# Layer-1 attention of a gated two-layer block: where the second exp lands, and in which units the maxima run

## The chip, the cores and the metric

The kernel runs on one core of a Trainium2 chip. Times are microseconds of device time. TensorE, VectorE, ScalarE and GpSimd have a queue each and meet at semaphores that the kernel sets by hand; SyncE issues DMAs. A queue is worked in program order.

## The reference, cut to what matters

`x` is 32 batches of 56 rows of 128; `ctx_768` is 32 batches of 1500 rows of 96. Two layers follow one another, each a gated cross-attention of `x` over the context and a gated feed-forward. The change is in the attention of layer 1, which has 16 heads of 64:

```
q = (x @ Wq).reshape(B, Nq, h, dh)
k = (context @ Wk).reshape(B, Nk, h, dh)
v = (context @ Wv).reshape(B, Nk, h, dh)
scores = einsum('bqhd,bkhd->bhqk', q, k) * scale
attn = softmax(scores, axis=-1)
out = einsum('bhqk,bkhd->bqhd', attn, v).reshape(B, Nq, h * dh) @ Wo + bo
```

The query and key weights are folded ahead of the stage, so a score is a product of 96 numbers per head and row with the raw context row, and the value weights are applied after the stage. What the stage itself does per batch is: scores, less a per-row bound on the maximum, exp, and the product of the exps with the context.

## The kernel before, in words

**Units.** One batch of layer 1 is worked in 24 units, `u` = 0 to 23. Unit `u` is half `h = u // 12` of the heads (8 heads x 56 rows = 448 columns) against chunk `j = u % 12` of the context (125 of 1500 rows). `body_c` is written three times, once per engine: ScalarE L647, VectorE L970, TensorE L1424. Batch 0 and batch 31 stand by themselves, the 30 between are a loop of 15 turns with two batches each.

**One unit.** TensorE makes the scores with two products (`qk`, L1415 and L1416: a high and a low fp16 part) into PSUM bank `u % 3`. ScalarE reads the bank twice: the first exp gives the fp16 high part in SBUF (L655), the second, with the bias ln 65, gives 65 times the exp in fp32 and goes back into the same PSUM bank (L656). VectorE makes the low part from them (L976): second exp less 64 times the high part, as fp16. TensorE multiplies high and low part by the high and low part of the context chunk (`values_c`, L1420 and L1421) and adds up in PSUM bank 3 + `h`; this is the "value product" of the unit. In two units of a batch, the `FULL` ones (5 and 17), ScalarE makes one fp32 exp into SBUF (L653), VectorE makes no low part, and TensorE takes one fp32 product (L1445) with an fp32 copy of chunk 5.

**Order on TensorE.** Position `u` of a batch holds, in this order: the scores of unit `u + 3` (`LEAD` = 3), one maximum's product, at two positions the shift, the value product of unit `u`, and at positions 2, 4, 10 and 13 six transposes that fill a quarter of the next batch's context (`FILL_AT`, L1304). The scores of unit `u + 3` go into the bank of unit `u`, so they wait for the low part of unit `u`; after a `FULL` unit they wait for its exp.

**Maxima.** The bound on each row of the next batch's scores takes 21 products of 500 columns (L1392, banks 5 and 6 in turn), one per position from 6 on: positions 6 to 23 and 0 to 2 of the next batch (`AHEAD` = 6). VectorE reduces each one position later, at 7 to 23 and 0 to 3 (L957), behind the low part of that position. The product of maximum `n` waits for the reduction of `n - 2`. After the 12th and the 21st, VectorE takes the negated maximum over them (L963); TensorE transposes it into one row (the "shift", L1401, four transposes for each half, at positions 19 and 6) and VectorE writes that row under the queries (L967, at positions 20 and 7, behind the low part). The scores of units 0 and 12 wait for their row. The shift also waits until earlier fills have left the bank that it shares with them.

**ScalarE** copies each fill out at units 5, 7, 13 and 16 (L593) and each finished half out at 3 and 15 (L645). Its exp of unit `u` waits for the value product of unit `u - 4`, whose buffers it writes (4 of each kind).

**GpSimd** splits a batch's raw context into high and low fp16 parts in four passes (L437, L443) and copies one chunk in fp32 (L450). It reads and writes SBUF, and starts when the last value product of the batch two before has been made.

Of the kernel before, what the change touches and what calls it, by code (L numbers as in the profile page):

```python
# [7 lines left out]
def flamingo_two_layer_kernel(nc, a, out):  # L8
# [20 lines left out]
    ACT = mybir.ActivationFunctionType  # L29
# [4 lines left out]
    C1 = C + 1  # L34
# [4 lines left out]
    J = 12  # L39
    RING = 8  # L40
    KP = NK // J
    H, DH = 16, 64
    HH = H // 2
    HQ = HH * S
# [10 lines left out]
    NREC = 7  # L55
# [4 lines left out]
    SPLIT = 64.0  # L60
# [3 lines left out]
    MU = 3 * (2 * HQ // QT)  # L64
# [1 line left out]
    FILL_AT = (2, 4, 10, 13)  # L66
    FILL_EVAC = (5, 7, 13, 16)
    LEAD = 3
    AHEAD = 6
    REDUCE_AT = AHEAD + 1  # L70
    SHIFT_AT = (19, 6)
    ROW_AT = (20, 7)
    ORDER = [NP] + list(range(NP))
    UN = 2 * J
    FULL_J = 5
    FULL = (FULL_J, J + FULL_J)
    NS = UN - len(FULL)
    NATW = C1 + 1
# [2 lines left out]
    with ctx:  # L81
# [6 lines left out]
        def wait(eng, s, value):  # L88

            if not isinstance(value, int) or value > 0:  # L90
                eng.wait_ge(s, value)


        ps = ctx.enter_context(nc.psum_tensor("ps", [128, 8, 512], fp32))
# [32 lines left out]
        P = [carve(HQ, rows=KP) for _ in range(4)]  # L127
# [118 lines left out]
        s = {n: sem("s_" + n) for n in names}  # L246
# [36 lines left out]
        def cols_of(g):  # L283

            return slice(g * GT, g * GT + GT) if isinstance(g, int) else bass.ds(g * GT, GT)

        def split_units(u):

            return u - sum(f < u for f in FULL)
# [223 lines left out]
        def _(eng):  # L513
# [133 lines left out]
            def body_c(b, k, first, last):  # L647
                for u in range(UN):
                    slot = u % 4
                    eng.wait_ge(s["qkC"], UN * b + u + 1)  # L650
                    wait(eng, s["pvC"], UN * b + u - 3)
                    if u in FULL:
                        eng.activation(P[u // J][:, :], ps[0:KP, u % 3, 0:HQ], ACT.Exp).then_inc(s["expC"], 1)  # L653
                    else:
                        eng.activation(P_hi[slot][:, :], ps[0:KP, u % 3, 0:HQ], ACT.Exp).then_inc(s["exhC"], 1)  # L655
                        eng.activation(ps[0:KP, u % 3, 0:HQ], ps[0:KP, u % 3, 0:HQ], ACT.Exp,  # L656
                                       bias=math.log(WHOLE)).then_inc(s["expC"], 1)
                    if u == LEAD and not first:
                        u_evac(b - 1, 1)
                    if u == J + LEAD:  # L660
                        u_evac(b, 0)
                    if u in FILL_EVAC and not last:
                        q = FILL_EVAC.index(u)
                        eng.wait_ge(s["fillC"], 4 * (b + 1) + q + 1)
                        fill_evac_c(q, 1 - k)
# [49 lines left out]
        def _(eng):  # L715
# [170 lines left out]
            def invert(span, ready, sig, steps=range(NREC)):  # L886

                v, parts = recip[:, span[0]:span[1]], parts_of(span)
                for n in steps:
                    if n == 0:  # L890
                        ins = eng.memset(parts, 0.0)
                    elif n == 1:
                        eng.wait_ge(ready, 16)
                        ins = eng.reciprocal(v, v)
                    else:
                        eng.wait_ge(sig, n)
                        if n % 2 == 0:
                            ins = eng.tensor_copy(truncated(parts[:, n // 2 - 1, :]), v)
                        else:
                            ins = eng.tensor_tensor(v, v, parts[:, n // 2 - 1, :], ALU.subtract)  # L900
                    ins.then_inc(sig, 1)
# [49 lines left out]
            def maximum(b, k, n):  # L951

                t, c = n // 3, n % 3
                if n == 0:
                    wait(eng, s["negC"], 2 * b)
                eng.wait_ge(s["maxC"], MU * b + n + 1)
                eng.tensor_reduce(mx[:, t, c:c + 1], ps[0:QT, 5 + (n + k) % 2, 0:KC], AX.X, ALU.max)\  # L957
                   .then_inc(s["redC"], 1)
                if n in (MU0 - 1, MU - 1):
                    ts = slice(0, MU0 // 3) if n < MU0 else slice(MU0 // 3, MU // 3)  # L960
                    eng.wait_ge(s["redC"], MU * b + n + 1)
                    wait(eng, s["mtC"], 2 * b)
                    eng.tensor_reduce(mneg[:, ts], mx[:, ts, :], AX.X, ALU.max, negate=True).then_inc(s["negC"], 1)  # L963
# [6 lines left out]
            def body_c(b, k, last):  # L970
                for u in range(UN):
                    slot = u % 4
                    if u not in FULL:
                        eng.wait_ge(s["exhC"], NS * b + split_units(u) + 1)
                        eng.wait_ge(s["expC"], UN * b + u + 1)
                        eng.scalar_tensor_tensor(P_lo[slot][:, :], P_hi[slot][:, :], -SPLIT, ps[0:KP, u % 3, 0:HQ],  # L976
                                                 ALU.mult, ALU.add).then_inc(s["ploC"], 1)
                    if u == ROW_AT[1]:
                        row_c(b, 1)
                    if u == ROW_AT[0] and not last:  # L980
                        row_c(b + 1, 0)
                    if last and u - REDUCE_AT in range(NREC):
                        invert(SPAN_D, s["sumD"], s["recD"], (u - REDUCE_AT,))
                    if u < MU + REDUCE_AT - UN:
                        maximum(b, k, UN - REDUCE_AT + u)
                    elif u >= REDUCE_AT and not last:
                        maximum(b + 1, 1 - k, u - REDUCE_AT)
            eng.wait_ge(s["zrow"], G)
            for n in range(UN - REDUCE_AT):
                maximum(0, 0, n)  # L990
                if n == MU0 - 1:
                    row_c(0, 0)
# [153 lines left out]
        def _(eng):  # L1146
# [257 lines left out]
            def qk(b, k, u):  # L1404
                h, j = u // J, u % J
                if j == 0:
                    eng.wait_ge(s["rowC"], 2 * b + h + 1)
                    eng.wait_ge(s["fevC"], 4 * b + 4)
                if (u - 3) % UN in FULL:
                    wait(eng, s["expC"], UN * b + u - 2)  # L1410
                elif u >= 3:
                    eng.wait_ge(s["ploC"], NS * b + split_units(u - 3) + 1)
                else:
                    wait(eng, s["ploC"], NS * b - (3 - u) + 1)
                eng.matmul(ps[:, u % 3, 0:HQ], T_hi[k][0:C1, j, :], AU16[0:C1, b, hi_at[h]:hi_at[h] + HQ], start=True, stop=False)  # L1415
                eng.matmul(ps[:, u % 3, 0:HQ], T_lo[k][0:C1, j, :], AU16[0:C1, b, lo_at[h]:lo_at[h] + HQ],  # L1416
                           start=False, stop=True).then_inc(s["qkC"], 1)
# [6 lines left out]
            def body_c(b, k, last):  # L1424
                for u in range(UN):
                    h, j = u // J, u % J
                    if u + LEAD < UN:
                        qk(b, k, u + LEAD)
                    elif not last:
                        qk(b + 1, 1 - k, u + LEAD - UN)  # L1430
                    if u < MU + AHEAD - UN:
                        maximum(b, k, UN - AHEAD + u)
                    elif u >= AHEAD and not last:
                        maximum(b + 1, 1 - k, u - AHEAD)
                    if u == SHIFT_AT[1]:
                        shift_c(b, 1, 4 * b + (4 if last else 6))
                    if u == SHIFT_AT[0] and not last:
                        shift_c(b + 1, 0, 4 * b + 8)
                    if j == 0:
                        wait(eng, s["uC"], 2 * b + h - 1)  # L1440
                    if u in FULL:
                        eng.wait_ge(s["expC"], UN * b + u + 1)
                        if u == FULL[0]:
                            eng.wait_ge(s["natC_full"], b + 1)
                        eng.matmul(ps[0:C1, 3 + h, 0:HQ], natF[k], P[h][:, :], start=False, stop=False)\  # L1445
                           .then_inc(s["pvC"], 1)
                    else:
                        eng.wait_ge(s["ploC"], NS * b + split_units(u) + 1)
                        values_c(ps[0:C1, 3 + h, 0:HQ], k, j, u % 4)
                    if u in FILL_AT and not last:  # L1450
                        fill_c(b + 1, FILL_AT.index(u), 1 - k)
            eng.wait_ge(s["alo"], H * G)
            for n in range(UN - AHEAD):
                maximum(0, 0, n)
                if n == MU0 - 1:
                    shift_c(0, 0, 4)
# [148 lines left out]
```

## Time and profile before

| what | value |
|---|---|
| runs, median of 3 (lowest to highest) | 1614.92 us (1610.29 to 1614.97) |
| the profiled execution's own time | 1607.1 us |
| its span, first to last instruction | 1605.4 us |
| mean granted TensorE clock over the span | 0.937 |
| TensorE / VectorE / ScalarE / GpSimd busy | 89% / 82% / 69% / 24% |
| layer-1 attention in the span | about 464 to 1383 us |

A row of the trace names the engine (PE is TensorE, PEld its weight loads, DVE VectorE, ACT ScalarE, POOL GpSimd), the line of the kernel and what is written from what. Matmuls are pipelined and their ends are modelled, so starts say more than durations. In a timeline, the bracket behind a row is the engine's idle time ahead of it and what ended that.

### The profile page before, as it was taken

The page shows a single profiled execution, that of the slowest core. Times are in us where ns is not written, and L with a number is a line of the kernel's source. Part 1 is how long each engine was busy: PE and PEld are TensorE (multiplying, and loading weights), DVE is VectorE, ACT ScalarE, POOL GpSimd, SP SyncE. Part 2 cuts the span into 40 slices and gives each one's busy share as a digit, 9 for nine tenths or more (in the row PEclk, how much of TensorE's full clock was granted, in tenths as well). Part 3 has the DMA queues.
Part 4 walks back from the last instruction along what each step waited for, and adds up shares of the span by engine and source line. Part 5 has one row for each costly group of instructions (what it writes and reads, how often), then busy time and mean ns, then how long its engine had stood idle before and what let it go on. Part 6 is the DMA issues. An engine that isn't in the chain of part 4 may idle for free.

```text
span 1605.4 us, 31232 instructions
## 1 busy us (share of the span) xinstructions
PE 1426.8 (89%) x8596; PEld 785.7 (49%) x8596; DVE 1317.1 (82%) x2729; ACT 1114.6 (69%) x2223; POOL 390.2 (24%) x301
## 2 busy tenths in 40 slices
PE   6768877869989999999999999999999999896987
PEld 5546666654634444444444444444444444444333
DVE  4589999745889889898898988989889899666884
ACT  0267777834758888888888888889888888401322
POOL 2266556430601211212112121121211211000333
PEclk8767788879979999999999999999999999998999
DMA  7112221000000000000000000000000100100000
GB/s 188 58 59 85 76 77 53 11 21 1 0 30 16 17 27 14 29 14 16 28 14 29 14 15 28 14 29 14 14 29 14 30 0 0 10 0 1 3 9 12
DMA packets 24002, 44.18 MB, mean 28 GB/s; under 512 B 7884, under 2 KB 15628, under 8 KB 23948
## 3 DMA queue, kind: packets, MB, share of 16 engines
q1 hardware_dynamic: 21200, 41.20, 7.9%
q10 hardware_dynamic: 2748, 2.29, 0.6%
q8 instruction: 30, 0.49, 0.1%
q14 instruction: 24, 0.20, 0.0%
HBM read 42.09 MB, written 0.92 MB: 27 GB/s over the span
## 4 chain that ended last, share of the span: by engine, by line
PE 60%; DVE 24%; issue 10%; ACT 3%; DVEq 2%; DMA 1%; POOL 1%; ACTq 0%; SPq 0%; POOLq 0%
PE ps L1415 9%; DVE work L976 7%; PE ps L1416 6%; PE ps L1392 6%; PE ps L1420 5%; PE ps L1421 5%; DVE mx L957 4%; PE ps L1487 3%; PE ps L1445 3%; DVE AU L804 3%; DVE mx L833 2%; PE ps L1304 2%; PE ps L1212 2%; PE ps L1234 2%; PE ps L1401 1%
## 5 line engine op out<-in xcount | busy, mean ns | idle before, releaser
L976 DVE SCALAR_TENSOR_TENSOR work<-w,ps 125x448 f16<-125x448 f16 x704 | 431.0, 612 | 40.4 <-ACT ps L656 38.7
L957 DVE TENSOR_REDUCE mx<-ps 128x1 f32<-128x500 f32 x672 | 451.9, 673 | 12.9 <-PE ps L1392 10.5
L655 ACT ACTIVATE w<-ps 125x448 f16<-125x448 f32 x704 | 384.9, 547 | 110.9 <-PE ps L1416 100.2
L656 ACT ACTIVATE ps<-ps 125x448 f32<-125x448 f32 x704 | 385.3, 547 | 0.0
L1415 PE MATMUL ps<-AU,work 97*128 (+1 forms) x768 | 276.0, 359 | 41.0 <-DVE work L976 37.3
L1416 PE MATMUL ps<-AU,work 97*128 (+1 forms) x768 | 271.2, 353 | 0.0
L1392 PE MATMUL ps<-work,AU 96*128 96x500 f16 x672 | 256.3, 382 | 3.8 <-DVE mx L957 1.8
L437 POOL TENSOR_TENSOR work<-work,part 125x576 f16<-125x576 f32 x64 | 72.1, 1147 | 745.2 <-PE ps L1421 737.6
L1420 PE MATMUL ps<-w,work 125*97 125x448 f16 x704 | 251.4, 357 | 0.6 <-DVE work L976 0.6
L1421 PE MATMUL ps<-work 125*97 125x448 f16 x704 | 247.1, 351 | 0.0
L1415 PEld LDWEIGHTS ps<-AU,work 97*128 97x128 f16 x768 | 74.0, 96 | 230.9 <-DVE work L976 169.0
L1420 PEld LDWEIGHTS ps<-w,work 125*97 125x97 f16 x704 | 88.3, 125 | 63.8 <-DVE work L976 2.2
L1421 PEld LDWEIGHTS ps<-work 125*97 125x97 f16 x704 | 88.3, 125 | 52.1 <-issue 0.4
L593 ACT ACTIVATE work<-ps 97x750 f16<-97x750 f16 x128 | 102.9, 804 | 15.5 <-PE ps L1304 15.5
L541 ACT ACTIVATE work<-ps 97x750 f16<-97x750 f16 x128 | 95.2, 802 | 18.6 <-PE ps L1234 17.6
L1392 PEld LDWEIGHTS ps<-work,AU 96*128 (+1 forms) x672 | 65.0, 97 | 75.2 <-DVE mx L957 9.3
L1416 PEld LDWEIGHTS ps<-AU,work 97*128 97x128 f16 x768 | 75.7, 99 | 27.8 <-issue 15.8
L833 DVE TENSOR_REDUCE mx<-ps 56x1 f32<-56x500 f32 x96 | 62.5, 666 | 19.0 <-PE ps L1241 18.1
L443 POOL TENSOR_TENSOR work<-work 125x576 f16<-125x576 f32 x64 | 77.9, 1238 | 0.0
L422 POOL TENSOR_TENSOR AU<-AU,nhalf 125x24 f32<-125x24 f32 x16 | 66.5, 4157 | 30.6 <-DVE AU L821 30.6
L1241 PE MATMUL ps<-work,AU 97*128 97x500 f16 x96 | 45.2, 471 | 29.0 <-DVE mx L833 21.6
L1304 PEld LDWEIGHTS ps<-idh,work 125*97 125x97 f16 x768 | 60.5, 126 | 21.2 <-POOL work L437 2.5
(239 smaller groups left out, 2284.1 us busy)
## 6 DMA issues: line engine op xcount, KB each, us to landing
work<-in_ctx_dram SPq DMA_DIRECT2D x40, 562.5 KB
AU<-in_ctx_dram SPq DMA_DIRECT2D x24, 562.5 KB
AU<-in_x_dram SPq DMA_DIRECT2D x1, 896.0 KB, 5.6
out_dram<-work SPq DMA_DIRECT2D x4, 224.0 KB, 2.5
AU<-in_L_xattn_Wq_dram ACTq DMA_DIRECT2D x1, 512.0 KB, 6.6
AU<-in_L_xattn_Wo_dram ACTq DMA_DIRECT2D x1, 512.0 KB, 10.0
wg<-in_L_ffn_w_gate_dram SPq DMA_DIRECT2D x1, 512.0 KB, 10.0
wu<-in_L_ffn_w_up_dram SPq DMA_DIRECT2D x1, 512.0 KB, 11.8
```

The lines of the kernel that those rows point to most:

```text
L541: eng.activation(T[k][0:C1, 6 * (q % 2):6 * (q % 2) + 6, 0:KP], src[:, :, 0:KP], ACT.Copy)\
L593: eng.activation(T[k][0:C1, 6 * (q % 2):6 * (q % 2) + 6, 0:KP], src[:, :, 0:KP], ACT.Copy)\
L655: eng.activation(P_hi[slot][:, :], ps[0:KP, u % 3, 0:HQ], ACT.Exp).then_inc(s["exhC"], 1)
L656: eng.activation(ps[0:KP, u % 3, 0:HQ], ps[0:KP, u % 3, 0:HQ], ACT.Exp, bias=math.log(WHOLE)).then_inc(s["expC"], 1)
L833: eng.tensor_reduce(mx0[:, c:c + 1], ps[0:S, 5 + c % 2, 0:KC], AX.X, ALU.max)\
L957: eng.tensor_reduce(mx[:, t, c:c + 1], ps[0:QT, 5 + (n + k) % 2, 0:KC], AX.X, ALU.max)\
L976: eng.scalar_tensor_tensor(P_lo[slot][:, :], P_hi[slot][:, :], -SPLIT, ps[0:KP, u % 3, 0:HQ], ALU.mult, ALU.add).then_inc(s["ploC"], 1)
L1392: eng.matmul(ps[0:QT, 5 + (n + k) % 2, 0:KC], AU16[0:C, b, at:at + QT], T_hi[k][0:C, 4 * c:4 * c + 4, 0:KP], start=True, stop=True).then_i ...
L1415: eng.matmul(ps[:, u % 3, 0:HQ], T_hi[k][0:C1, j, :], AU16[0:C1, b, hi_at[h]:hi_at[h] + HQ], start=True, stop=False)
L1416: eng.matmul(ps[:, u % 3, 0:HQ], T_lo[k][0:C1, j, :], AU16[0:C1, b, lo_at[h]:lo_at[h] + HQ], start=False, stop=True).then_inc(s["qkC"], 1)
L1420: eng.matmul(dst, nat_hi[k][:, j, 0:C1], P_hi[slot][:, :], start=(j == 0), stop=False)
L1421: eng.matmul(dst, nat_lo[k][:, j, 0:C1], P_lo[slot][:, :], start=False, stop=(j == J - 1))\
```

## The change

The second exp goes into PSUM only in units 0 to 5; in the others it goes into the fp32 SBUF buffer `P[u % 4]` that the `FULL` units use, and VectorE reads it there. The scores of unit `u + 3` wait for the low part of unit `u` only where `u` is in 0 to 5, and for its second exp otherwise. The maxima's products stand at positions 6 to 17, 19 to 22, and 0 to 4 of the next batch; each reduction is one position later. The `FULL` units are 8 and 20. The shift and the row of the second half move from positions 6 and 7 to 7 and 8. Of the maxima of batch 0, 16 instead of 18 stand ahead of it. `INVERT_AT` keeps the old value of `REDUCE_AT` for the last batch.

```diff
@@ -66,13 +66,15 @@
     FILL_AT = (2, 4, 10, 13)
     FILL_EVAC = (5, 7, 13, 16)
     LEAD = 3
-    AHEAD = 6
-    REDUCE_AT = AHEAD + 1
-    SHIFT_AT = (19, 6)
-    ROW_AT = (20, 7)
+    MAX_AT = tuple(range(6, 18)) + (19, 20, 21, 22, 24, 25, 26, 27, 28)
+    REDUCE_AT = tuple(u + 1 for u in MAX_AT)
+    INVERT_AT = 7
+    SHIFT_AT = (19, 7)
+    ROW_AT = (20, 8)
+    IN_PSUM = range(6)
     ORDER = [NP] + list(range(NP))
     UN = 2 * J
-    FULL_J = 5
+    FULL_J = 8
     FULL = (FULL_J, J + FULL_J)
     NS = UN - len(FULL)
     NATW = C1 + 1
@@ -284,6 +286,10 @@
 
             return slice(g * GT, g * GT + GT) if isinstance(g, int) else bass.ds(g * GT, GT)
 
+        def whole_c(u):
+
+            return ps[0:KP, u % 3, 0:HQ] if u in IN_PSUM else P[u % 4][:, :]
+
         def split_units(u):
 
             return u - sum(f < u for f in FULL)
@@ -650,10 +656,10 @@
                     eng.wait_ge(s["qkC"], UN * b + u + 1)
                     wait(eng, s["pvC"], UN * b + u - 3)
                     if u in FULL:
-                        eng.activation(P[u // J][:, :], ps[0:KP, u % 3, 0:HQ], ACT.Exp).then_inc(s["expC"], 1)
+                        eng.activation(P[slot][:, :], ps[0:KP, u % 3, 0:HQ], ACT.Exp).then_inc(s["expC"], 1)
                     else:
                         eng.activation(P_hi[slot][:, :], ps[0:KP, u % 3, 0:HQ], ACT.Exp).then_inc(s["exhC"], 1)
-                        eng.activation(ps[0:KP, u % 3, 0:HQ], ps[0:KP, u % 3, 0:HQ], ACT.Exp,
+                        eng.activation(whole_c(u), ps[0:KP, u % 3, 0:HQ], ACT.Exp,
                                        bias=math.log(WHOLE)).then_inc(s["expC"], 1)
                     if u == LEAD and not first:
                         u_evac(b - 1, 1)
@@ -973,20 +979,20 @@
                     if u not in FULL:
                         eng.wait_ge(s["exhC"], NS * b + split_units(u) + 1)
                         eng.wait_ge(s["expC"], UN * b + u + 1)
-                        eng.scalar_tensor_tensor(P_lo[slot][:, :], P_hi[slot][:, :], -SPLIT, ps[0:KP, u % 3, 0:HQ],
+                        eng.scalar_tensor_tensor(P_lo[slot][:, :], P_hi[slot][:, :], -SPLIT, whole_c(u),
                                                  ALU.mult, ALU.add).then_inc(s["ploC"], 1)
                     if u == ROW_AT[1]:
                         row_c(b, 1)
                     if u == ROW_AT[0] and not last:
                         row_c(b + 1, 0)
-                    if last and u - REDUCE_AT in range(NREC):
-                        invert(SPAN_D, s["sumD"], s["recD"], (u - REDUCE_AT,))
-                    if u < MU + REDUCE_AT - UN:
-                        maximum(b, k, UN - REDUCE_AT + u)
-                    elif u >= REDUCE_AT and not last:
-                        maximum(b + 1, 1 - k, u - REDUCE_AT)
+                    if last and u - INVERT_AT in range(NREC):
+                        invert(SPAN_D, s["sumD"], s["recD"], (u - INVERT_AT,))
+                    if u + UN in REDUCE_AT:
+                        maximum(b, k, REDUCE_AT.index(u + UN))
+                    elif u in REDUCE_AT and not last:
+                        maximum(b + 1, 1 - k, REDUCE_AT.index(u))
             eng.wait_ge(s["zrow"], G)
-            for n in range(UN - REDUCE_AT):
+            for n in range(sum(u < UN for u in REDUCE_AT)):
                 maximum(0, 0, n)
                 if n == MU0 - 1:
                     row_c(0, 0)
@@ -1406,12 +1412,11 @@
                 if j == 0:
                     eng.wait_ge(s["rowC"], 2 * b + h + 1)
                     eng.wait_ge(s["fevC"], 4 * b + 4)
-                if (u - 3) % UN in FULL:
+                w = (u - 3) % UN
+                if w in IN_PSUM and w not in FULL:
+                    eng.wait_ge(s["ploC"], NS * b + split_units(w) + 1)
+                else:
                     wait(eng, s["expC"], UN * b + u - 2)
-                elif u >= 3:
-                    eng.wait_ge(s["ploC"], NS * b + split_units(u - 3) + 1)
-                else:
-                    wait(eng, s["ploC"], NS * b - (3 - u) + 1)
                 eng.matmul(ps[:, u % 3, 0:HQ], T_hi[k][0:C1, j, :], AU16[0:C1, b, hi_at[h]:hi_at[h] + HQ], start=True, stop=False)
                 eng.matmul(ps[:, u % 3, 0:HQ], T_lo[k][0:C1, j, :], AU16[0:C1, b, lo_at[h]:lo_at[h] + HQ],
                            start=False, stop=True).then_inc(s["qkC"], 1)
@@ -1428,10 +1433,10 @@
                         qk(b, k, u + LEAD)
                     elif not last:
                         qk(b + 1, 1 - k, u + LEAD - UN)
-                    if u < MU + AHEAD - UN:
-                        maximum(b, k, UN - AHEAD + u)
-                    elif u >= AHEAD and not last:
-                        maximum(b + 1, 1 - k, u - AHEAD)
+                    if u + UN in MAX_AT:
+                        maximum(b, k, MAX_AT.index(u + UN))
+                    elif u in MAX_AT and not last:
+                        maximum(b + 1, 1 - k, MAX_AT.index(u))
                     if u == SHIFT_AT[1]:
                         shift_c(b, 1, 4 * b + (4 if last else 6))
                     if u == SHIFT_AT[0] and not last:
@@ -1442,7 +1447,7 @@
                         eng.wait_ge(s["expC"], UN * b + u + 1)
                         if u == FULL[0]:
                             eng.wait_ge(s["natC_full"], b + 1)
-                        eng.matmul(ps[0:C1, 3 + h, 0:HQ], natF[k], P[h][:, :], start=False, stop=False)\
+                        eng.matmul(ps[0:C1, 3 + h, 0:HQ], natF[k], P[u % 4][:, :], start=False, stop=False)\
                            .then_inc(s["pvC"], 1)
                     else:
                         eng.wait_ge(s["ploC"], NS * b + split_units(u) + 1)
@@ -1450,7 +1455,7 @@
                     if u in FILL_AT and not last:
                         fill_c(b + 1, FILL_AT.index(u), 1 - k)
             eng.wait_ge(s["alo"], H * G)
-            for n in range(UN - AHEAD):
+            for n in range(sum(u < UN for u in MAX_AT)):
                 maximum(0, 0, n)
                 if n == MU0 - 1:
                     shift_c(0, 0, 4)
```

## Rows read from the trace of the kernel before

**Rows 1.** Busy time by stretch, 863 to 920 us: PE, PEld, DVE, ACT, POOL, PEclk, DMA.

```profile
863.00:920.00 57.00, 54.45 (x299) 26.84 (x298) 51.06 (x94) 50.28 (x105) 9.70 (x10) 1.00 0.06 20
```

**Rows 2.** Timeline of GpSimd in the stage: start us, us, engine, line, operation.

```profile
899.49 2.25 POOL L437 TENSOR_TENSOR work<-work,part 125x576 f16<-125x576 f32 x2 [23.82 <-PE ps L1421]
901.70 2.43 POOL L443 TENSOR_TENSOR work<-work 125x576 f16<-125x576 f32 x2
...
1330.53 2.25 POOL L437 TENSOR_TENSOR work<-work,part 125x576 f16<-125x576 f32 x2 [23.93 <-PE ps L1421]
```

**Rows 3.** Who waited for whom, 550 to 1350 us: us in total, times, longest.

```profile
PEld ps L1415 <- DVE work L976: 147.0, 376, 0.8
...
DVE AU L967 <- PE ps L1401: 39.9, 55, 1.2
...
DVE work L976 <- ACT ps L656: 29.0, 56, 0.7
...
DVE mx L957 <- PE ps L1392: 7.3, 27, 0.3
```

**Rows 4.** Timeline of the stage, 900 to 920 us, mostly VectorE.

```profile
900.94 0.61 DVE L976 SCALAR_TENSOR_TENSOR work<-w,ps 125x448 f16<-125x448 f16 x1
...
902.06 0.61 DVE L976 SCALAR_TENSOR_TENSOR work<-w,ps 125x448 f16<-125x448 f16 x1
...
902.59 0.67 DVE L957 TENSOR_REDUCE mx<-ps 128x1 f32<-128x500 f32 x1
...
903.59 0.62 DVE L976 SCALAR_TENSOR_TENSOR work<-w,ps 125x448 f16<-125x448 f16 x1
...
904.82 0.62 DVE L976 SCALAR_TENSOR_TENSOR work<-w,ps 125x448 f16<-125x448 f16 x1 [0.60 <-ACT ps L656]
...
907.19 0.38 PE L1401 MATMUL ps<-idh,mneg 128*1 128x128 f16 x4
...
907.74 0.38 DVE L967 TENSOR_SCALAR AU<-ps 1x448 f16 x1 [1.25 <-PE ps L1401]
...
918.78 0.38 PE L1392 MATMUL ps<-work,AU 96*128 96x500 f16 x1
...
919.20 0.68 DVE L957 TENSOR_REDUCE mx<-ps 128x1 f32<-128x500 f32 x1 [0.27 <-PE ps L1392]
```

**Rows 5.** Chain of waits, 900 to 930 us: start us, us on the chain, what.

```profile
912.80 0.33 PE ps L1304 x6
913.13 0.19 PE ps L1415
...
913.51 0.21 PE ps L1392
...
920.14 0.76 PE ps L1445 x2
```

**Rows 6.** ScalarE: two lines' durations (ns min/median/max), then its timeline.

```profile
L653 ACT ACTIVATE work<-ps x64: 544/567/580, 471.9 to 1375.2; 125x448 f32<-125x448 f32 x64
...
L656 ACT ACTIVATE ps<-ps x704: 538/538/603, 465.8 to 1380.8; 125x448 f32<-125x448 f32 x176
...
916.93 0.83 ACT L593 ACTIVATE work<-ps 97x750 f16<-97x750 f16 x1
...
917.61 0.58 ACT L653 ACTIVATE work<-ps 125x448 f32<-125x448 f32 x1
...
918.03 0.59 ACT L655 ACTIVATE w<-ps 125x448 f16<-125x448 f32 x1
```

**Rows 7.** Timeline outside the stage, two SBUF inputs; last, the low part's durations.

```profile
212.74 2.30 POOL L427 TENSOR_TENSOR work<-work 125x1152 f16<-125x1152 f32 x1 [4.99 <-ACT work L561]
...
214.20 0.90 DVE L812 TENSOR_TENSOR AU<-AU 125x24 f32<-125x24 f32 x1
...
381.69 2.77 DVE L924 TENSOR_TENSOR AU<-AU 128x448 f16<-128x448 f32 x5 [0.92 <-ACT AU L617]
...
L976 DVE SCALAR_TENSOR_TENSOR work<-w,ps x704: 560/610/623, 466.4 to 1381.5; 125x448 f16<-125x448 f16 x176
```

## The prediction

> **What bounds the kernel now.** The change touches one stage, layer-1 attention, so I read the stretches of that stage first [rows 1]: of 57 us VectorE is busy 51, ScalarE 50, TensorE 54 (modelled), and the granted clock is 1.00, so the clock plays no part. Three engines near 90% say that a schedule, not an engine, sets the pace. The batch is measured by GpSimd's split, which a batch's last value product releases: it starts at 899.49 and, 15 batches on, at 1330.53 us [rows 2], so 431.04 / 15 = 28.74 us a batch. There are 32.
>
> Next, who waits for whom [rows 3], over 550 to 1350 us (28 batches). VectorE idles 39.9 us for the transposes ahead of the row, 29.0 us for the second exp, 7.3 us for a maximum's product: 76.2 / 28 = 2.72 us a batch. TensorE's weight load waits 147 us for VectorE's low part.
>
> Then the timeline of two places, for VectorE's own queue [rows 4]. Starts give what each step takes back to back: low part to low part with a maximum between 1.12 (900.94 to 902.06), low part to maximum 0.53, so maximum to low part 0.59; with the negated maximum behind it 1.00 (902.59 to 903.59), so 0.41 more; the row takes about 0.42 (its 0.38 and the gap). A batch holds 22 low parts, 21 maxima, 2 negations, 2 rows: 11.66 + 12.39 + 0.82 + 0.84 = 25.7 us. With 2.72 idle that is 28.4; 0.3 is lost around waits, where neighbours can't overlap by their 0.08 (902.59 starts before 902.06 + 0.61).
>
> TensorE's queue from the chain of waits [rows 5]: 0.19 a product, 0.21 a maximum, 0.33 six transposes, 0.76 a fp32 chunk; the shift's transposes take about 0.3. A plain unit (two score products, one maximum, two value products) is 0.97. A batch has 92 fp16 products for scores and values (48 + 44), 17.5, and 4.4 + 1.3 + 0.6 + 1.5 beside them: 25.3. So a unit with a maximum costs VectorE 1.12 and TensorE 0.97, while the sums of a batch are nearly equal.
>
> That is the flaw the rows show: units 20 to 3 ask 1.12 and more of VectorE and 0.97 of TensorE, and then units 4 to 6 have no maximum on VectorE, which needs 0.53, 0, 0.53 where TensorE needs 1.09, 1.14, 1.27. Adding the slower engine over stretches: units 8 to 19, 13.1; 20 to 3, 9.6; 4 to 6, 3.5; 7, 1.5: 27.7, most of the 28.74. VectorE idles 0.60 ahead of 904.82 and 1.25 ahead of 907.74, just there [rows 4].
>
> **The change, part by part.**
>
> Maxima with pauses, fp32 chunks at units 8 and 20, shift and row of the second half one unit later: the counts stay, so both sums stay; only the order moves. No instruction is added, and no DMA moves. VectorE now has no maximum at units 6, 19 and 0, and a row and a maximum but no low part at 8 and 20. The running difference VectorE minus TensorE then stays within about 0.7 us either side.
>
> Score products of unit u + 3 wait for the exp of unit u, not its low part, when u is 6 to 23: this wait [rows 3] is released about 0.6 us earlier. Late next is the value product of unit u, which still needs the low part and has the rest of TensorE's queue behind it.
>
> The exps into SBUF: 16 a batch, 512 in all. ScalarE's rows [rows 6] bound it: median 538 ns into PSUM, 567 ns for the fp32 exp into SBUF, so 0.029 x 512 = 15 us above; below, by starts, 917.61 to 918.03 is 0.42 where a pair with the next start is 0.89, so 0.02 less each, 13 us. ScalarE's batch by starts is 22 x 0.89 + 4 x 0.44 + 4 x 0.68 (916.93 to 917.61) = 24.1 us, under VectorE's 25.7, so I take 0; without that cover it would be the 15.
>
> The low part with both inputs in SBUF: five back-to-back subtractions of 448 columns, both inputs in SBUF, take 2.77 us [rows 7], (2.77 - 0.62) / 4 = 0.54 a start against 0.53 now: 0.01 x 512 = 5 us above. Below: the low part's shortest is 560 ns, its median 610, so 0.05 x 512 = 26 us. I take 0, since the subtraction is the nearer row.
>
> GpSimd as a new neighbour: a small VectorE operation with two SBUF inputs that starts at 214.20 lasts 0.90 and ends at 215.10, right behind GpSimd's pass (212.74 + 2.30 = 215.04) [rows 7]. So such an operation is held until GpSimd is done. The Trainium skill, "SBUF — State Buffer", section Who interferes with whom, says the same: a VectorE instruction with two SBUF inputs contends with a GpSimd one that reads SBUF, and whichever comes second waits out the other. The trace agrees with it.
> GpSimd's four passes take 901.70 + 2.43 - 899.49 = 4.64 us [rows 2], with a short copy behind them. Their release, value product 23, is itself released 1.12 - 0.66 = 0.46 ahead of low part 0 and ends some 0.2 after it. So GpSimd is done at about 5.2 on a clock that starts with low part 0; units 0 to 5 still read PSUM, and low part 6 comes at 6.95 (below). With 1.7 us to spare I take 0.
>
> The schedule, from low part 0 at time 0. A low part releases TensorE 0.66 later (0.61 + 0.05).
> - Unit 0's bank is still freed by its low part, so TensorE's unit 0 starts at 0.66. Its maximum follows two score products, 0.38, and reaches VectorE 0.42 later (918.78 to 919.20 [rows 4]): 1.46. VectorE stands ready at 1.06: 0.40 idle.
> - TensorE needs 0.97 + 0.97 + 1.30 + 0.97 + 1.30 + 0.76 + 0.97 = 7.24 for units 0 to 6, 0.1 of waits, and 0.59 to the shift at 8.6. The row follows 0.55 later (907.19 to 907.74 [rows 4]): 9.15. VectorE arrives at 8.19 + 0.40 = 8.6: 0.55 idle. Low part 6 stood at 6.95.
> - VectorE then runs 0.42 + 0.59 + 9 x 1.12 to low part 18 at 20.24. TensorE's value product 18 waits for it (20.90), the shift comes at 21.87, the row at 22.42; VectorE is there at 22.30: 0.12 idle.
> - Row, maximum and 3 x 1.12: 26.8, the next low part 0.
> That is 1.07 idle instead of 2.72. Of the 0.3 lost around waits I keep 0.2: 27.0 us a batch, 1.74 less. ScalarE, followed with the same steps, is ahead throughout; tightest is exp 7, 0.15 before its low part.
>
> Batches 0 to 30 gain 31 x 1.74 = 54 us; the last prepares no successor and I take 0 there. Two of the 18 maxima that run alone ahead of batch 0 move into it: 2 x 0.59 = 1.2. Sum 55: 1607.1 - 55 = 1552 for the profiled execution. The median of the runs shown is 7.8 above that execution, so 1614.9 - 55 = 1560 on its scale, and since executions fall on both I say **1558**.
>
> **The rivals** (times on the median's scale).
> *Small gain.* The shift-to-row handshake is kept. If it keeps its 39.9 / 28 = 1.43 a batch, and the new 0.40 comes beside the 7.3 / 28 = 0.26, idle is 2.1: 0.63 x 31 = 20 us, 1595. For it: TensorE is still the later engine from unit 0 to 7. Against: units 4 to 6 now hold 3.0 us of VectorE's work where they held 1.1. 0.18.
> *Slower: GpSimd's hold.* If low parts 6 and 7 meet GpSimd's last two passes, they are held up to 2.43 against 1.74 gained: 0.69 x 31 = 21 us more, 1635. It decides once GpSimd ends 1.7 us later against VectorE than worked out; but VectorE would have to run two units further ahead, and three score banks hardly let it. 0.06.
> *Larger gain.* VectorE never idles: 25.8 a batch, 2.9 x 31 = 91, 1524. For: only 1.07 is left, in three places, and a shorter low part [rows 7] would do as well. Against: each of the three is a wait in program order. The Trainium skill, "VectorE: DVE Perf Modes", in its table of the TRN2 errata, gives 58 cycles for an SBUF source and 120 for PSUM. By that rule 16 low parts a batch save 62 cycles each, an estimate of 1.0 us; the trace's 0.54 against 0.53 speaks against it. 0.10.
> *It does nothing*: the value product's wait for the low part is the binding one and the new order only moves the idle time: within 5 us of now. 0.06.
>
> **How the numbers follow.** Forecast (1540 to 1576) 0.60, the rivals as above. The range, 1532 to 1598, takes the forecast, nearly all of the small gain and part of the larger one; the unknown costs (15 and 5 up, 13 and 26 down) lie inside. A difference under 0.3%, 5 us, can't be told from none here. Faster: 0.60 + 0.18 + 0.10 = 0.88; the same 0.05; slower 0.07, the hold and a share of the last.
>
> **What would show it.** GpSimd's batch starts 27 us apart. VectorE's idle time for the transposes down from 1.43 to about 0.7 a batch, for the second exp near 0, for a maximum's product up to 0.4. The low part's median near 610 to 620 ns; one of over 1 us beside a GpSimd pass would be the hold. 1.43 still ahead of the row makes the small gain right; a batch at 28.7 with other names in the waits, the last rival; and a batch under 26 the larger gain.

## The result, and the profile after

The changed kernel takes 1565.06 us (median of 4 runs, 1560.27 to 1567.37) against 1612.61 for the kernel before in the same comparison: a ratio of 0.9708, 95% interval 0.9669 to 0.9747, so 41 to 53 us less where the prediction said 55. The forecast of 1558 us was 7 too low, and 1565 lies inside its range. The profiled execution takes 1564.49 us, its span is 1562.8.

Busy time by stretch, two batches of the stage in the changed kernel (columns as in [rows 1]):

```profile
881.00:935.40 54.40, 52.80 (x299) 27.96 (x298) 51.36 (x95) 49.70 (x106) 9.72 (x11) 1.00 0.06 21
```

The same 51 us of VectorE's work now fill 54.4 us and not 57; the granted clock is 1.00 as in [rows 1]. GpSimd's timeline, for the length of a batch as in [rows 2]:

```profile
908.29 2.25 POOL L443 TENSOR_TENSOR work<-work,part 125x576 f16<-125x576 f32 x2 [22.35 <-PE ps L1426]
910.50 2.43 POOL L449 TENSOR_TENSOR work<-work 125x576 f16<-125x576 f32 x2
...
1288.39 2.25 POOL L443 TENSOR_TENSOR work<-work,part 125x576 f16<-125x576 f32 x2 [22.35 <-PE ps L1426]
```

14 batches in 380.10 us: 27.15 us a batch, 1.58 less than 28.74. Who waited for whom, 550 to 1300 us, 28 batches, to be read beside [rows 3] (lines are 5 or 6 further down now: L982 is the low part, L963 the maximum, L973 the row, L1407 the shift, L1420 the scores, L1425 the value product):

```profile
PEld ps L1425 <- DVE work L982: 46.7, 137, 0.6
PEld ps L1420 <- DVE work L982: 28.6, 70, 0.9
...
DVE AU L973 <- PE ps L1407: 25.5, 56, 0.7
...
DVE mx L963 <- PE ps L1398: 10.6, 28, 0.4
```

VectorE's wait for the second exp is gone from the list, its wait for the transposes fell from 39.9 to 25.5 us, and the scores' wait for the low part from 147.0 to 28.6. The value product is late next, as the prediction had it. VectorE's queue over one batch, cut to the rows with an idle time ahead of them and those around:

```profile
902.62 0.17 DVE L969 TENSOR_REDUCE mneg<-mx 128x4 f16<-128x12 f32 x1
902.81 0.63 DVE L982 SCALAR_TENSOR_TENSOR work<-w,work 125x448 f16<-125x448 f16 x1
903.71 0.38 DVE L973 TENSOR_SCALAR AU<-ps 1x448 f16 x1 [0.28 <-PE ps L1407]
...
908.08 1.14 DVE L982 SCALAR_TENSOR_TENSOR work<-w,ps 125x448 f16<-125x448 f16 x2
909.55 0.68 DVE L963 TENSOR_REDUCE mx<-ps 128x1 f32<-128x500 f32 x1 [0.33 <-PE ps L1398]
...
917.38 0.38 DVE L973 TENSOR_SCALAR AU<-ps 1x448 f16 x1 [0.69 <-PE ps L1407]
```

These are the three places that the schedule named, and no other is left.

### The profile page after: what moved, and what is told of

It reads as the page before. It is cut to its first block, busy times and chain, and to the rows that moved or that the text cites. A ratio compares the mean times of both kernels' runs of the same rounds, so it can differ in the third digit from the quotient of the medians.

```text
span 1562.8 us, 31607 instructions
## 1 busy us (share of the span) xinstructions
PE 1401.6 (90%) x8596; PEld 807.3 (52%) x8596; DVE 1312.9 (84%) x2729; ACT 1097.0 (70%) x2223; POOL 390.3 (25%) x301
## 4 chain that ended last, share of the span: by engine, by line
PE 51%; DVE 27%; issue 12%; ACT 5%; DVEq 2%; DMA 1%; POOL 1%; ACTq 1%; SPq 0%; POOLq 0%
DVE mx L963 11%; PE ps L1420 5%; DVE work L982 5%; PE ps L1421 5%; PE ps L1425 4%; PE ps L1398 4%; PE ps L1426 4%; PE ps L1492 3%; DVE AU L810 2%; DVE mx L839 2%; PE ps L1218 2%; PE ps L1240 2%; ACT w L661 2%; PE ps L1450 2%; PE ps L1407 1%
## 5 line engine op out<-in xcount | busy, mean ns | idle before, releaser
L963 DVE TENSOR_REDUCE mx<-ps 128x1 f32<-128x500 f32 x672 | 451.7, 673 | 18.0 <-PE ps L1398 15.4
L661 ACT ACTIVATE w<-ps 125x448 f16<-125x448 f32 x704 | 402.4, 572 | 88.9 <-PE ps L1421 82.1
L982 DVE SCALAR_TENSOR_TENSOR work<-w,work 125x448 f16<-125x448 f16 x512 | 313.4, 617 | 4.3 <-ACT work L662 2.8
L662 ACT ACTIVATE work<-ps 125x448 f32<-125x448 f32 x512 | 299.6, 585 | 0.0
L1420 PE MATMUL ps<-AU,work 97*128 (+1 forms) x768 | 273.4, 356 | 18.9 <-DVE work L982 18.9
L1425 PE MATMUL ps<-w,work 125*97 125x448 f16 x704 | 255.4, 363 | 5.6 <-DVE work L982 5.4
L1425 PEld LDWEIGHTS ps<-w,work 125*97 125x97 f16 x704 | 87.4, 124 | 110.2 <-DVE work L982 57.8
L1420 PEld LDWEIGHTS ps<-AU,work 97*128 97x128 f16 x768 | 74.3, 97 | 96.4 <-DVE work L982 34.5
L982 DVE SCALAR_TENSOR_TENSOR work<-w,ps 125x448 f16<-125x448 f16 x192 | 114.7, 611 | 1.5 <-ACT w L661 1.5
L599 ACT ACTIVATE work<-ps 97x750 f16<-97x750 f16 x128 | 106.8, 834 | 6.6 <-PE ps L1310 6.6
L547 ACT ACTIVATE work<-ps 97x750 f16<-97x750 f16 x128 | 95.2, 802 | 18.6 <-PE ps L1240 18.1
L662 ACT ACTIVATE ps<-ps 125x448 f32<-125x448 f32 x192 | 104.7, 545 | 0.0
```

The lines of the kernel that those rows point to most:

```text
L547: eng.activation(T[k][0:C1, 6 * (q % 2):6 * (q % 2) + 6, 0:KP], src[:, :, 0:KP], ACT.Copy)\
L599: eng.activation(T[k][0:C1, 6 * (q % 2):6 * (q % 2) + 6, 0:KP], src[:, :, 0:KP], ACT.Copy)\
L662: eng.activation(whole_c(u), ps[0:KP, u % 3, 0:HQ], ACT.Exp, bias=math.log(WHOLE)).then_inc(s["expC"], 1)
L1425: eng.matmul(dst, nat_hi[k][:, j, 0:C1], P_hi[slot][:, :], start=(j == 0), stop=False)
```

## The experiments

All ratios are against the kernel before, run on the same chip beside them.

**The order alone.** Every second exp in PSUM, every score product waiting for the low part; the new places of maxima, chunks, shift and row stay.

```diff
-    IN_PSUM = range(6)
+    IN_PSUM = range(24)
...
-                if w in IN_PSUM and w not in FULL:
-                    eng.wait_ge(s["ploC"], NS * b + split_units(w) + 1)
+                if w not in FULL:
+                    wait(eng, s["ploC"], NS * b + (split_units(w) + 1 if u >= 3 else u - 2))
```

> Only the new places of maxima, fp32 chunks, shift and row; every second exp goes to PSUM and every score product waits for the low part, as before. Theory (the order does most of it, the earlier release of the score products the rest): the stretches are balanced, but TensorE is held at the head of each unit in units 9 to 20 too, some 0.4 to 0.6 us a batch more than the changed kernel's 27.15, so 27.6 to 27.8 us a batch, 1577 to 1587 us against 1612.6 before, ratio 0.978 to 0.984. Rival 1 (the release of the score products is what gained): the batch stays at 28.5 or more, ratio above 0.995. Rival 2 (the order alone): 27.15 us, ratio 0.971.

Measured: 1610.65 us, ratio 0.9986 (0.9972 to 1.0). My expectation was wrong by its whole gain. The timeline around the row of unit 20 shows where the gain went:

```profile
923.23 0.17 DVE L969 TENSOR_REDUCE mneg<-mx 128x4 f16<-128x12 f32 x1
923.42 0.62 DVE L982 SCALAR_TENSOR_TENSOR work<-w,ps 125x448 f16<-125x448 f16 x1
924.10 0.36 PE L1420 MATMUL ps<-AU,work 97*128 x1 [0.50 <-DVE work L982]
924.30 0.35 PE L1421 MATMUL ps<-AU,work 97*128 x1
924.49 0.38 PE L1398 MATMUL ps<-work,AU 96*128 96x500 f16 x1
...
924.79 0.39 PE L1407 MATMUL ps<-idh,mneg 128*1 128x128 f16 x4
...
925.34 0.38 DVE L973 TENSOR_SCALAR AU<-ps 1x448 f16 x1 [1.30 <-PE ps L1407]
```

The negated maximum is ready at 923.40, but the shift stands in TensorE's queue behind score products that wait for low part 19, which VectorE makes after it. The shift starts 1.4 us after that, and in unit 20, now a chunk unit without a low part, VectorE has nothing to do meanwhile. In the changed kernel those products wait for the exp only, and the same wait is 0.28. In the kernel before, whose unit 20 has a low part, it was 0.19:

```profile
923.14 0.38 DVE L967 TENSOR_SCALAR AU<-ps 1x448 f16 x1 [0.19 <-PE ps L1401]
```

Over this batch VectorE idles 0.43 and 0.33 us at maxima, 0.74 ahead of the row of unit 8 and 1.30 here, 2.80 in all. Before it was 0.60, 0.43, 1.25, 0.27 and 0.19 over a batch, 2.74. So the order wins time around units 4 to 7 and gives it back, at unit 20 above all.

**The release alone.** Exps in SBUF from unit 6 on and the earlier release; the old places.

```diff
-    MAX_AT = tuple(range(6, 18)) + (19, 20, 21, 22, 24, 25, 26, 27, 28)
+    MAX_AT = tuple(range(6, 27))
...
-    SHIFT_AT = (19, 7)
-    ROW_AT = (20, 8)
+    SHIFT_AT = (19, 6)
+    ROW_AT = (20, 7)
...
-    FULL_J = 8
+    FULL_J = 5
```

> Only the second exp in SBUF from unit 6 on, with the score products waiting for it; maxima, fp32 chunks, shift and row stand where they stood before. Theory: units 4 to 6 still have no maximum, VectorE still idles ahead of the row of unit 7; the wider slack takes 0.4 to 0.9 us off 28.74, so 27.8 to 28.3 us a batch, ratio 0.983 to 0.993. Rival 1 (release alone): 27.15, ratio 0.971. Rival 2 (order alone): 28.7, ratio within 0.003 of 1.

Measured: 1596.81 us, ratio 0.9909 (0.9884 to 0.9934), 28.23 us a batch, as the theory said. Order alone and release alone give 2 and 15 us, together 47: in this form each needs the other. What the order gives without the release, once the shift is out of its way, is a run further down.

**The wait for the low part kept**, exps in SBUF and the new order (the second hunk of the order alone).

> The changed kernel, exps in SBUF from unit 6 on, but all score products wait for the low part as before. Theory (the place of the exp is free in itself, only the release matters): the same as the order alone, 27.6 to 27.8 us a batch, within 0.3% of that run. Rival (reading or writing SBUF is itself faster or slower): over 0.3% away from it, up to 15 us above by ScalarE's 29 ns an exp or up to 26 us below by a shorter low part.

Measured: 1614.59 us, ratio 1.0004 (0.999 to 1.0019). It is 0.2% from the order alone, whose size I had wrong, so where the exp is written and read costs or gains nothing that shows; a few us would not show between these two runs. This run differs from the changed kernel in the wait alone, so with the new order the gain comes from the release that the SBUF buffer permits.

**All units in SBUF.**

```diff
-    IN_PSUM = range(6)
+    IN_PSUM = ()
```

> The changed kernel with the second exp in SBUF in all units, so that low parts 0 to 5 have two SBUF inputs while GpSimd splits a batch. Theory (a two-input SBUF operation and a GpSimd pass hold each other): some low parts last up to 1.8 us, four or five units of a batch lose about 0.6 us each, 1.5 to 2.5 us a batch after what idle time takes up, 28.7 to 29.6 us a batch, about the time of before or slower, ratio 0.998 to 1.03. Rival (no hold, and units 3 to 8 released earlier too): the idle 0.33 us at unit 1 goes, 26.8 us a batch, ratio 0.964.

Measured: 1612.68 us, ratio 0.9989 (0.9974 to 1.0004), 28.87 us a batch: the whole gain is lost. Timelines of VectorE and GpSimd at the start of a batch:

```profile
845.80 2.10 DVE L982 SCALAR_TENSOR_TENSOR work<-w,work 125x448 f16<-125x448 f16 x2
847.82 0.67 DVE L963 TENSOR_REDUCE mx<-ps 128x1 f32<-128x500 f32 x1
848.41 0.97 DVE L982 SCALAR_TENSOR_TENSOR work<-w,work 125x448 f16<-125x448 f16 x1
849.31 0.66 DVE L963 TENSOR_REDUCE mx<-ps 128x1 f32<-128x500 f32 x1
849.90 1.07 DVE L982 SCALAR_TENSOR_TENSOR work<-w,work 125x448 f16<-125x448 f16 x1
...
851.48 1.07 DVE L982 SCALAR_TENSOR_TENSOR work<-w,work 125x448 f16<-125x448 f16 x1
...
846.01 2.89 POOL L443 TENSOR_TENSOR work<-work,part 125x576 f16<-125x576 f32 x2 [22.16 <-PE ps L1426]
848.87 3.20 POOL L449 TENSOR_TENSOR work<-work 125x576 f16<-125x576 f32 x2
```

Low parts 0 and 1 take 2.10 us together and not 1.14 (the first keeps its 0.62, the second lasts 1.57), the next three 0.97 to 1.07 and not 0.62, and GpSimd's pairs of passes 2.89 and 3.20 and not 2.25 and 2.43: both sides wait. That sums to 2.2 us a batch on VectorE. The wait of 0.4 at maxima is gone in exchange, and 27.15 + 2.2 - 0.4 is 28.95, where 28.87 was measured. The maxima, which read PSUM, keep their 0.67 beside the same passes. It is what the Trainium skill, "SBUF — State Buffer", section Who interferes with whom, says of two SBUF inputs, and the reason for keeping the units beside GpSimd's passes in PSUM.

**Unit 0 in SBUF too, units 1 to 5 in PSUM.**

```diff
-    IN_PSUM = range(6)
+    IN_PSUM = range(1, 6)
```

> The changed kernel with unit 0's second exp in SBUF as well, so units 1 to 5 stay in PSUM and the score products of unit 3 wait for exp 0 and no longer for low part 0. Theory (TensorE is late from unit 0 to the row of unit 8 because unit 0 is released by the low part): the idle 0.33 to 0.40 us of VectorE at the maximum of unit 1 goes, and of the 0.69 ahead of the row of unit 8 up to 0.3; low part 0 starts 0.2 us ahead of GpSimd's first pass, so it is the pass that waits. 26.5 to 26.8 us a batch, ratio 0.957 to 0.964. Rival (TensorE's own work sets units 0 to 7): the 0.33 only moves into the wait for the row, 27.1, ratio 0.971. Rival (GpSimd's hold): a low part of over 1 us, ratio above 0.975.

Measured: 1547.34 us, ratio 0.9575 (0.9555 to 0.9594), 26.69 us a batch. The wait at the maximum of unit 1 is gone; that ahead of the row of unit 8 stays 0.69, so that half of the expectation failed. Low part 0 starts 0.22 us ahead of the pass, and the pass waits, not the low part; the last row is that of unit 8:

```profile
738.29 0.62 DVE L982 SCALAR_TENSOR_TENSOR work<-w,work 125x448 f16<-125x448 f16 x1
...
738.51 2.51 POOL L443 TENSOR_TENSOR work<-work,part 125x576 f16<-125x576 f32 x2 [21.59 <-PE ps L1426]
...
747.18 0.38 DVE L973 TENSOR_SCALAR AU<-ps 1x448 f16 x1 [0.69 <-PE ps L1407]
```

**The shifts earlier in TensorE's queue.** In `body_c` of TensorE:

```diff
+                    if u == SHIFT_AT[1]:
+                        shift_c(b, 1, 4 * b + (4 if last else 6))
                     if u + LEAD < UN:
                         qk(b, k, u + LEAD)
...
+                    if u == SHIFT_AT[0] and not last:
+                        shift_c(b + 1, 0, 4 * b + 8)
                     if u + UN in MAX_AT:
...
-                    if u == SHIFT_AT[1]:
-                        shift_c(b, 1, 4 * b + (4 if last else 6))
-                    if u == SHIFT_AT[0] and not last:
-                        shift_c(b + 1, 0, 4 * b + 8)
```

> The changed kernel with the two shifts earlier in TensorE's own order: at position 7 ahead of the score products, at position 19 ahead of the maximum's product. Theory (the handshake from shift to row is what is left): VectorE's idle time for the transposes falls from 0.91 to about 0.1 to 0.3 us a batch, 26.4 to 26.6 us a batch, ratio 0.954 to 0.960. Rival (TensorE is the later engine there, and what is gained at the row comes back as a wait one or two units later): 27.0 or more, ratio above 0.968.

Measured: 1545.42 us, ratio 0.9573 (0.9554 to 0.9591), 26.63 us a batch. VectorE's wait for the transposes is off the list of 550 to 1250 us altogether; what is left there is its wait at maxima, about 0.5 a batch:

```profile
DVE mx L963 <- PE ps L1398: 13.2, 41, 0.5
```

**Both.**

> Both of them: unit 0 in SBUF and the shifts earlier. Theory (VectorE paces the stage once its three waits are gone): 25.8 to 26.1 us a batch, ratio 0.944 to 0.951, and VectorE's idle time in the stage near 0. Rival (TensorE's 25.3 us a batch and its small waits for the low part become the bound): 26.3 or more, ratio above 0.955.

Measured: 1530.25 us, ratio 0.9473 (0.9456 to 0.949), 26.16 us a batch, faster than either kernel of this study. The ratio is in the range of the theory, the batch just above it. Its busy time over two batches, the shares of its chain of waits over the same stretch, and who waited for whom from 550 to 1250 us:

```profile
731.44:783.75 52.31, 52.31 (x300) 28.17 (x299) 51.32 (x95) 49.48 (x105) 9.96 (x10) 1.00 0.06 22
```
```profile
by line: PE ps L1420 19.0%; PE ps L1421 17.5%; PE ps L1398 17.4%; PE ps L1425 17.1%; PE ps L1426 16.1%; PE ps L1450 5.7%; PE ps L1310 5.0%; PE ps L1407 2.4%
```
```profile
PEld ps L1420 <- DVE work L982: 23.8, 80, 0.4
PEld ps L1425 <- DVE work L982: 20.6, 67, 0.4
...
DVE mx L963 <- PE ps L1398: 2.5, 13, 0.2
```

VectorE's waits are down to 2.5 us, 0.1 a batch, and the chain is TensorE's products from end to end. Both engines are busy for 51 to 52 of 52.3 us. TensorE's ends are modelled, though, and its weight loads still wait for low parts, so which of the two sets the pace now is not shown.

**The order alone, shift of position 19 first.** The order alone, with that shift ahead of the score products.

> The order alone (all second exps in PSUM, all score products waiting for the low part), but with the shift of position 19 ahead of everything else at that position. Theory (the order alone gained nothing because that shift stands behind score products that wait for low part 19, which VectorE makes after the negated maximum, so the row of unit 20 waits 1.30 us): most of that wait goes, 1.0 to 1.2 us a batch, 27.5 to 27.7 us a batch, ratio 0.976 to 0.980. Rival (the order alone is bound by the low part's release in every unit): within 0.3% of the order alone, ratio 0.996 to 1.001.

Measured: 1586.68 us, ratio 0.9823 (0.9807 to 0.9839), 27.92 us a batch. 24 us come back by moving four small transposes in a queue, somewhat less than expected and far from the rival. So the order, with that one move in it, gains 28 us against the kernel before without the release. The wait of 1.30 is gone; the row of unit 8 still costs 0.73, and maxima wait 0.33 to 0.44:

```profile
756.94 0.68 DVE L963 TENSOR_REDUCE mx<-ps 128x1 f32<-128x500 f32 x1 [0.33 <-PE ps L1398]
758.35 0.38 DVE L973 TENSOR_SCALAR AU<-ps 1x448 f16 x1 [0.73 <-PE ps L1407]
...
772.36 0.68 DVE L963 TENSOR_REDUCE mx<-ps 128x1 f32<-128x500 f32 x1 [0.44 <-PE ps L1398]
```

**The chunks back at 5 and 17** in the changed kernel (`FULL_J = 5`).

> The changed kernel with the fp32 chunks back at units 5 and 17, all else as changed. Theory (the pauses of the maxima and the release carry the gain; the place of the chunk only decides what VectorE does while a row is on its way): with a low part ahead of the row at units 8 and 20 the waits for the row shrink, a maximum at unit 17 waits instead; 26.8 to 27.4 us a batch against 27.15, ratio 0.962 to 0.978. Rival (the chunk's place is a needed part of the balance): 27.8 us or more, ratio above 0.985.

Measured: 1571.8 us, ratio 0.9723 (0.9698 to 0.9748), 27.40 us a batch, at the upper end of the theory. The waits moved as it said: from 550 to 1250 us VectorE waits 5.3 us for the transposes, 0.2 a batch, and 26.0 at maxima, 1.0 a batch.

**The maxima back in one run** in the changed kernel (the first two hunks of the release alone).

> The changed kernel with the maxima without pauses at positions 6 to 26 again, and shift and row of the second half at 6 and 7; release and chunks at 8 and 20 as changed. Theory (the pauses carry the gain that the release alone does not give): units 3 to 6 again have little work for VectorE while units 9 to 2 have it without a break, 27.9 to 28.4 us a batch, ratio 0.984 to 0.996. Rival (the chunk's place carries it): 27.2 to 27.5, ratio 0.971 to 0.977.

Measured: 1573.01 us, ratio 0.9732 (0.971 to 0.9754), 27.43 us a batch: here the rival was right. VectorE's idle rows after unit 3, first of the release alone and then of this kernel:

```profile
924.43 0.62 DVE L982 SCALAR_TENSOR_TENSOR work<-w,work 125x448 f16<-125x448 f16 x1 [0.72 <-ACT work L662]
925.36 0.62 DVE L982 SCALAR_TENSOR_TENSOR work<-w,work 125x448 f16<-125x448 f16 x1 [0.31 <-ACT work L662]
927.23 0.38 DVE L973 TENSOR_SCALAR AU<-ps 1x448 f16 x1 [1.24 <-PE ps L1407]
```
```profile
919.01 0.63 DVE L982 SCALAR_TENSOR_TENSOR work<-w,work 125x448 f16<-125x448 f16 x1 [0.18 <-ACT work L662]
919.95 0.63 DVE L982 SCALAR_TENSOR_TENSOR work<-w,work 125x448 f16<-125x448 f16 x1 [0.31 <-ACT work L662]
921.44 0.38 DVE L973 TENSOR_SCALAR AU<-ps 1x448 f16 x1 [0.87 <-PE ps L1407]
```

2.27 us of idle time become 1.36 by the chunk's place alone. With the release given, either move, the pauses (with shift and row one unit later) or the chunk, takes about 1 us a batch of that idle time, and the second adds only 0.25 to 0.28 us a batch to it. So the theory of this run and the one before it, that the pauses carry the gain, holds only in part. No run has the old order with the release and the shift ahead of the score products.

## Why the prediction was right, point by point

**The batch.** Predicted 27.0, measured 27.15. The three waits that the schedule left were put at 0.40, 0.55 and 0.12 and measure 0.33, 0.69 and 0.28: 1.30 and not 1.07. That is the term that was mis-sized, by 0.23 us a batch. It lies ahead of the two rows. From low part 0 and low part 18 to their shifts TensorE was given 8.6 and 1.63 us (20.24 to 21.87), and it took 8.75 and 1.78, in part because the transposes started 0.30 us behind the start of the maximum's product, where 0.21 was counted:

```profile
916.53 0.38 PE L1398 MATMUL ps<-work,AU 96*128 96x500 f16 x1
916.83 0.39 PE L1407 MATMUL ps<-idh,mneg 128*1 128x128 f16 x4
```

The rest of VectorE's time, 27.15 - 1.30 = 25.85, is within 0.1 of the 25.7 + 0.2 that it was put at. Over 31 batches the gain is 49 and not 54 us.

**The sum.** From the first maximum to the release of the work behind the stage it went from 452.03 to 1382.81 before and goes from 457.53 to 1338.23 after: 930.8 and 880.7, 50 us less. In the profiled pair 5.5 us of that don't show, because the changed execution reached the stage that much later, in code that the diff does not touch. Another 2 us are lost behind the stage, and 1607.1 - 1564.5 = 42.6 is left. The medians, 47.5 apart, are the better number.

**A slip ahead of the sum.** The sum over stretches of the kernel before, 27.7, is too small: it comes out only if its first two terms take the negated maximum at 0.2 us, where the prediction's own step is 0.41. With that they are 13.3 and 9.8, and the sum is 28.1, nearer to 28.74. Nothing else was worked out from it.

**The costs put at nothing.** The low part with two SBUF inputs has a median of 616 ns, that from PSUM 610:

```profile
L982 DVE SCALAR_TENSOR_TENSOR work<-w,work x512: 561/616/627, 480.6 to 1336.9; 125x448 f16<-125x448 f16 x171
L982 DVE SCALAR_TENSOR_TENSOR work<-w,ps x192: 610/610/621, 470.8 to 1320.7; 125x448 f16<-125x448 f16 x192
```

The nearest row, the subtraction of [rows 7], was the right guide; the 58 and 120 cycles of the Trainium skill, "VectorE: DVE Perf Modes", table of the TRN2 errata, would make the SBUF one faster, and the trace does not show it. GpSimd's hold stayed away because of the order of time that was worked out: its last pass ends at 910.50 + 2.43 = 912.93 and low part 6 starts at 914.94, about 2 us later. The run with all units in SBUF shows the price of it: 2.2 us a batch, where the slower rival was given 2.4.

**What the reason lacked.** The prediction laid the loss to the uneven stretches and the gain to evening them out, and it was not asked what each part is worth alone. The order alone is worth nothing as built (0.9986): a second wait, the shift behind score products that wait for low part 19, takes the time back, and moving the shift gives it back (0.9823). That the wait shows because unit 20 has no low part to cover it is read from the rows, not tried by itself. The schedule put that place near what it measured, 0.12 against 0.28, because it was followed through with the release in it. And the pauses and the chunk's move are not both needed: with the release, either does most of the levelling.

**The rivals.** The small gain did not come: the row's wait fell from 1.43 to 25.5 / 28 = 0.91 a batch and the second exp's to 0. The larger gain needs the three waits to go; with all three attacked, by two more edits, it is 0.9473, 1530 us, close to the 1524 that it was given.

## What to carry to other kernels

Where three engines are near 90% busy and none is full, add each engine's work by stretch and look for stretches in which a different engine is ahead; then follow each semaphore that is waited for behind something else in the same queue, since a small instruction at the wrong place of a queue (here four transposes, 24 us) can undo the levelling. A buffer that frees a bank earlier was worth 15 us by itself and 47 together with an order that can use the slack, so such parts are to be tried together before one is thrown away. Two SBUF inputs on VectorE are to be kept apart in time from GpSimd's passes; here that was worth the whole gain.

## What had not been expected of the hardware

ScalarE's fp32 exp into SBUF has the longer duration in its row, and still lets the next instruction start sooner. Its timeline in the changed kernel, the end of a unit in PSUM and then two units in SBUF:

```profile
911.08 0.56 ACT L662 ACTIVATE ps<-ps 125x448 f32<-125x448 f32 x1
911.54 0.56 ACT L661 ACTIVATE w<-ps 125x448 f16<-125x448 f32 x1
...
913.53 0.58 ACT L662 ACTIVATE work<-ps 125x448 f32<-125x448 f32 x1
913.95 0.59 ACT L661 ACTIVATE w<-ps 125x448 f16<-125x448 f32 x1
914.38 0.60 ACT L662 ACTIVATE work<-ps 125x448 f32<-125x448 f32 x1
914.80 0.87 ACT L599 ACTIVATE work<-ps 97x750 f16<-97x750 f16 x1
```

From an exp into PSUM to the next start it is 0.46 us, from one into SBUF 0.42, while the durations climb from 0.56 to 0.60 as the queue runs on without a gap. Over 500 to 1300 us, wherever the next instruction starts before the exp's row ends, the medians are the same 0.46 and 0.42. No run separates the place of the output from the fact that the exp into PSUM reads and writes one bank. So the 567 against 538 ns of [rows 6], the bound of 15 us, measured instructions that overlap more, not slower ones: a cost on a busy queue is read from starts.
